# A gated cross-attention and ternary FFN layer: reordering the first batch, the border and ScalarE's queue

**Trace summary.** One profiled execution on the slowest core, in us unless ns is written; L12 is line 12 of the kernel. 1 busy time (PEld: TensorE's weight loads), 2 busy tenths in 40 slices (PEclk: granted clock), 3 DMA queues, 4 the chain that ended last, 5 costly groups with the idle time before them and its releaser, 6 DMA issues.

```text
span 1327.5 us, 29138 instructions
## 1 busy us (share of the span) xinstructions
PE 1257.5 (95%) x12579; PEld 979.8 (74%) x12579; DVE 752.0 (57%) x1326; ACT 542.9 (41%) x926; POOL 249.6 (19%) x239
## 2 busy tenths in 40 slices
PE   6999999999999999999999999999798989989985
PEld 6798989988889988898989898887344444444442
DVE  4255526535644653663555375356677777777773
ACT  3355454534343444243433434343244443444432
POOL 1001102101100100200111011022133333343321
PEclk9999999999999999999999999999899999999997
DMA  5143423332331222333234222524333444334432
GB/s 176 51 148 127 136 65 114 91 86 63 101 106 56 69 69 78 87 97 86 62 77 107 71 77 65 169 56 141 108 88 91 99 101 103 90 89 97 103 70 60
DMA packets 182384, 123.85 MB, mean 93 GB/s; under 512 B 123184, under 2 KB 148304, under 8 KB 182128
## 3 DMA queue, kind: packets, MB, share of 16 engines
q1 hardware_dynamic: 182256, 121.98, 33.5%
HBM read 79.87 MB, written 19.40 MB: 75 GB/s over the span
## 4 chain that ended last, share of the span: by engine, by line
PE 70%; DVE 16%; issue 5%; POOL 4%; ACT 4%; DMA 1%; SPq 0%; POOLq 0%; ACTq 0%; DVEq 0%
PE m_banks L1159 16%; PE m_banks L1160 15%; PE m_banks L1161 15%; PE bank L1254 7%; PE m_banks L1297 7%; DVE u L996 5%; DVE um L1000 4%; POOL uround L632 4%; PE bank L1230 3%; ACT sg L734 2%; PE m_banks L1369 2%; PE bank L1270 2%; DVE hs L977 1%; DVE h L976 1%; PE bank L1238 1%
## 5 line engine op out<-in xcount | busy, mean ns | idle before, releaser
L1159 PE MATMUL m_banks<-ctxT_hi,wkT_hi 128*128 128x362 f32 x512 | 172.2, 336 | 1.3 <-DVE ctxT_lo L875 1.3
L755 ACT ACTIVATE kT_qT<-m_banks,bias_col 128x361 f32<-128x361 f32 x128 | 72.0, 564 | 245.6 <-PE m_banks L1161 245.6
L1160 PE MATMUL m_banks<-ctxT_lo,wkT_hi 128*128 128x362 f32 x512 | 168.7, 330 | 0.0
L1161 PE MATMUL m_banks<-ctxT_hi,wkT_lo 128*128 128x362 f32 x512 | 168.6, 329 | 0.0
L1068 DVE SCALAR_TENSOR_TENSOR vones<-m_banks,maskT,bv_masked 128x512 f32<-128x512 f32 (+1 forms) x96 | 72.1, 751 | 167.8 <-PE m_banks L1161 167.8
L875 DVE TENSOR_TENSOR ctxT_lo<-bank,ctxT_hi 128x512 fp32r<-128x512 f32 (+1 forms) x96 | 63.4, 660 | 171.0 <-ACT ctxT_hi L660 170.8
L1159 PE MATMUL m_banks<-wvT_hi,ctxT_hi 128*128 128x512 f32 (+1 forms) x384 | 158.1, 412 | 0.8 <-ACT kmap L677 0.8
L570 POOL TENSOR_TENSOR bv_masked<-bv_bc,maskT 128x1536 f32<-128x1536 f32 x32 | 89.8, 2807 | 331.7 <-DVE vones L1068 324.2
L1160 PE MATMUL m_banks<-wvT_lo,ctxT_hi 128*128 128x512 f32 (+1 forms) x384 | 151.9, 395 | 0.0
L1161 PE MATMUL m_banks<-wvT_hi,ctxT_lo 128*128 128x512 f32 (+1 forms) x384 | 151.8, 395 | 0.0
L1396 PE MATMUL m_banks<-wgvT,hT 128*128 128x512 bf16 x544 | 127.3, 385 | 21.3 <-DMA hT<-hq 16.0
(11 more groups left out here) (140 smaller groups left out, 2146.8 us busy)
## 6 DMA issues: line engine op xcount, KB each, us to landing
ctx_nat<-in_ctx SPq DMA_DIRECT2D x32, 512.0 KB, 5.1
w_stage<-in_L_ffn_w_gv SPq DMA_DIRECT2D x32, 512.0 KB, 3.9
w_stage<-in_L_ffn_w_out SPq DMA_DIRECT2D x16, 512.0 KB, 4.3
ctx_nat<-in_ctx SPq DMA_DIRECT2D x32, 210.0 KB, 5.4
x_nat<-in_x SPq DMA_DIRECT2D x8, 800.0 KB
attn_scratch<-attn_sb SPq DMA_DIRECT2D x32, 200.0 KB, 3.9
attn_in<-attn_scratch SPq DMA_DIRECT2D x25, 256.0 KB, 2.9
x_in<-in_x SPq DMA_DIRECT2D x25, 256.0 KB, 3.2
```

What stands on the lines that cost most here:

```text
L755: nc.scalar.activation(kT[:, c, :], m_bank(("kt", r, c))[:, 0:SK], ACT.Identity, bias=bias_col[:, 1, c:c + 1]).then_inc(kt_ok, 1)
L1159: nc.tensor.matmul(out_, lh, rh, start=(k == 0), stop=False)
L1160: nc.tensor.matmul(out_, lh, rl, start=False, stop=False)
L1161: last = nc.tensor.matmul(out_, ll, rh, start=False, stop=(k == len(steps) - 1))
```

**Timings so far.**

| what | us |
|---|---|
| median of 3 runs (lowest, highest) | 1331.35 (1326.55, 1333.13) |
| the profiled execution's own time | 1329.26 |
| its span | 1327.5 |
| PE busy, 0 to 45 us (first batch) | 32.47 of 45 |
| PE busy, 45 to 915 us (the other batches) | 867.03 of 870 |
| PE busy, 915 to 985 us (border) | 59.20 of 70 |
| PE busy, 985 to 1310 us (tile loop) | 291.53 of 325 |
| PE busy, 1310 to 1327 us (end) | 7.22 of 17 |

**Task.**

```python
# x (32,100,512), ctx (32,361,512), H=512, NH=16 heads of HD=32, FD=64 features, hidden 2048
q = heads(layernorm(x), Wq, bq); k = heads(ctx, Wk, bk); v = heads(ctx, Wv, bv)
q_prime = relu(einsum('bhnd,fd->bhnf', q, Wqf))
k_prime = relu(einsum('bhnd,fd->bhnf', k, Wkf)) * mask
kv = einsum('bhnf,bhne->bhfe', k_prime, v)
out = einsum('bhmf,bhfe->bhme', q_prime, kv) / (einsum('bhmf,bhf->bhm', q_prime, k_prime.sum(2)) + 1e-8)
x = x + tanh(g_xattn) * (merge(out) @ Wo.T + bo)
y = layernorm(x); h = rmsnorm(y) * w_norm
value, gate = split(quant8(h) @ ternary(w_gv).T)
x = x + tanh(g_ffn) * (y + quant8(value * silu(gate)) @ ternary(w_out).T)
```

**Change tried.** Three places. First batch: Wk is loaded in quarters, the first ahead of the context, and each quarter's transpose stands between the keys; x and Wv are loaded ahead of the small tensors; Wv's, x's and Wq's transposes are spread around the mapped keys. Border: `project(1)` moves ahead of the last batch's mapped keys, the product of the gate pairs uses two bank pairs up to n = 9, and the reciprocals and attention rows of the last batch move behind the first products. Tile loop: on ScalarE `silu` 0 and 1 stand ahead of the two halves of `u_bf16`, and these ahead of `base_row` and `take_in`.

```diff
 (sync)
-                    load_weight("k", wk_ld)
+                    load_key_weight(0)          # rows m*P:(m+1)*P of Wk, own semaphore wk_ld[m]
                     load_ctx(0, 0)
+                    for m in range(1, KC):
+                        load_key_weight(m)
+                    load_x(0)
+                    load_weight("v", wv_ld)
                     (small tensors; load_x(0) and load_weight("v") stood behind them)
...
 (tensor, first batch)
-                    pe.wait_ge(wk_ld, 16)
-                    for m in range(KC):
-                        setup_weight("k", m, m)
...
                             for m in range(KC):
+                                if opening:
+                                    pe.wait_ge(setup_lo, m + 1)
                                 keys(g, r, m)
+                                if opening and m < 2:
+                                    setup_weight("k", m + 2, m + 2)
+                                if opening and m == 2:
+                                    setup_small()
...
                             if opening:
-                                setup_small()
+                                setup_mask()
                                 pe.wait_ge(wv_ld, 16)
+                                for m in range(2):
+                                    setup_weight("v", m, START_DONE + m)
+                                pe.wait_ge(setup_lo, START_DONE)
+                                pe.wait_ge(kt_ok, KC)
+                                mapped_keys(g, r, (0, 1))
                                 for m in range(KC):
                                     transpose_x(g, mode, m)
-                                    setup_weight("v", m, START_DONE + m)
-                                pe.wait_ge(setup_lo, START_DONE)
+                                    if m < 2:
+                                        setup_weight("v", m + 2, START_DONE + m + 2)
...
+                    setup_weight("k", 0, 0)
                     for j in range(NT):
                         transpose_ctx(0, "start", 0, j)
-                    pe.wait_ge(setup_lo, KC)
+                    setup_weight("k", 1, 1)
 (tensor, border)
                             if turns:
...
+                            else:
+                                project(1)
...
-                            if b >= B - 2:
+                            if b == B - 2:
                                 m_take(g, ("wo", r, 0))
-                                project(b - (B - 2))
+                                project(0)
...
-                        elif n < 6:
+                        elif n < 10:
                             pe.wait_ge(u_ok, n - 1)
-                        elif n == 6:
+                        elif n == 10:
                             pe.wait_ge(attn_ok, 4 * B)
 (scalar, first batch)
+                                if opening and c < 2:
+                                    setup_weight("k", c + 2, c + 2)
+                                if opening and c == 2:
+                                    setup_small()
+                                if opening and c == 0:
+                                    act.wait_ge(small_ld, 16 * SMALL_LOADS)
                                 act.wait_ge(kt_mm, b * KC + c + 1)
...
 (vector, border)
-                    for b in (B - 2, B - 1):
-                        if b == B - 1:
-                            products(0, 0)
-                            products(0, 1)
-                            residual_norm(2)
-                            products(0, 2)
-                            products(0, 3)
-                        reciprocals(b)
-                        for w in range(2):
-                            attn_rows(b, w)
+                    reciprocals(B - 2)
+                    for w in range(2):
+                        attn_rows(B - 2, w)
+                    products(0, 0)
+                    products(0, 1)
+                    residual_norm(2)
+                    products(0, 2)
+                    products(0, 3)
                     u_scale(0)
+                    products(1, 0)
+                    reciprocals(B - 1)
+                    products(1, 1)
                     scales(2)
-                    products(1, 0)
                     weighted(2)
-                    for j in range(1, JB - 1):
-                        products(1, j)
+                    products(1, 2)
                     rounded(2)
-                    products(1, JB - 1)
+                    products(1, 3)
                     u_scale(1)
+                    for w in range(2):
+                        attn_rows(B - 1, w)
 (scalar, tile loop)
                     for i in range(3, NTILE + 2):
-                        if active(i, 2):
-                            u_bf16(i - 2)
                         if active(i, 1):
                             silu(i - 1, 0)
+                        u_bf16(i - 2, 0)
+                        if active(i, 1):
+                            silu(i - 1, 1)
+                        u_bf16(i - 2, 1)
                         if active(i, 0):
                             base_row(i)
                         if active(i, -1):
                             take_in(i + 1)
                         if active(i, 1):
-                            for j in range(1, JB):
-                                silu(i - 1, j)
+                            silu(i - 1, 2)
+                            silu(i - 1, 3)
                         if active(i, 0):
                             h_bf16(i)
```

More of the change, by code:

```diff
@@ L179, in wo_bank @@
             def wo_bank(t):
-                return m_bank(("wo", GB - 2 + t, 0)) if t < 2 else bank[WO]
+                return m_bank(("wo", GB - 2, 0)) if t == 0 else bank[WO]
             def gv_pair(n):
-                first = (2, 4)[n % 2] if n < 6 else (6, 2, 4)[n % 3]
+                first = (2, 4)[n % 2] if n < 10 else (4, 6, 2)[n % 3]
                 return bank[first], bank[first + 1]
@@ L189, in flamingo_gated_layer @@
             ATTN_BANKS = (6, 7)
-            small_ld, bv_ld, wq_ld, wk_ld, wv_ld, wo_ld, x_ld = (sem(n) for n in (
-                "small_ld", "bv_ld", "wq_ld", "wk_ld", "wv_ld", "wo_ld", "x_ld"))
+            small_ld, bv_ld, wq_ld, wv_ld, wo_ld, x_ld = (sem(n) for n in (
+                "small_ld", "bv_ld", "wq_ld", "wv_ld", "wo_ld", "x_ld"))
+            wk_ld = [sem(f"wk_ld{m}") for m in range(KC)]
             ctx_ld = [sem(f"ctx_ld{i}") for i in range(2)]
@@ L275, in t_bank @@
                 if mode == "start":
-                    return bank[T_BANKS[(job[2] + NT) % 2]]
+                    return bank[T_BANKS[job[2]] if job[2] < 2 else M_BANKS[-1]]
                 return bank[T_BANKS[T_RING[mode].index(job) % 2]]
@@ L469, in load_first, with load_key_weight @@
                         load_gate_value(0)
-                    load_weight("k", wk_ld)
+                    def load_key_weight(m):
+                        sp.dma_start(w_nat["k"][:, m, :], a["L0_xattn_Wk"][m * P:(m + 1) * P, :]).then_inc(wk_ld[m], 16)
+                    load_key_weight(0)
                     load_ctx(0, 0)
+                    for m in range(1, KC):
+                        load_key_weight(m)
+                    load_x(0)
+                    load_weight("v", wv_ld)
                     for i, n in enumerate(("L0_xattn_Wqf", "L0_xattn_Wkf")):
@@ L479, in _ @@
                                      allow_slow_non_contiguous=True).then_inc(small_ld, 16)
-                    load_x(0)
                     sp.dma_start(bv_bc[:], a["L0_xattn_bv"].partition_broadcast(P)).then_inc(bv_ld, 16)
@@ L483, in _ @@
                     sp.dma_start(gates[:, 1:2], a["g_ffn"].partition_broadcast(P)).then_inc(bv_ld, 16)
-                    load_weight("v", wv_ld)
                     load_weight("q", wq_ld)
@@ L598, in front @@
                     def front(t):
-                        powers(t)
+                        if t != 2:
+                            powers(t)
                         if t + 1 < NTILE:
@@ L624, in _ @@
                     for i in range(2, NTILE + 2):
+                        if i == 2:
+                            powers(2)
                         if active(i, 2):
@@ L735, in silu, with u_bf16 @@
                                              scale=c1[:, t % UN:t % UN + 1]).then_inc(sg_ok, 1)
-                    def u_bf16(t):
-                        for w in range(2):
[L740 to L744, removed]
+                    def u_bf16(t, w):
+                        half = slice(w * HID // 2, (w + 1) * HID // 2)
+                        act.wait_ge(uround_ok, 2 * t + w + 1)
+                        if t:
+                            act.wait_ge(uT_ld[(t - 1) % 2], turned(t - 1, 2))
+                        nc.scalar.activation(uq[:, half], uround[:, half], ACT.Copy, bias=-ROUND).then_inc(uq_ok, 1)
                     def group(g, mode):
@@ L757, in group @@
                             if opening:
-                                setup_small()
```

(109 more changed lines are left out.)

**Estimate beforehand.** TensorE, busy 867 of 870 us between 45 and 915 us, was taken to bound the loop after the change. Border 8 + first batch 5 + loop 6 = 19 us, so 1331 becomes 1312 us; 8 in 10 between 1301 and 1323.

**After the run.** Run time went down by 1.2%.

The changed kernel takes 1312.78 us (median of 4 runs, 1310.08 to 1314.16) beside 1328.95 us of the kernel before (4 runs): a ratio of 0.9875, 95% interval 0.9847 to 0.9903, so 16.2 us less. The profiled execution took 1310.08 us, its span is 1308.4 us beside 1327.5 us before.

A forecast was written before the change was run, and what follows sets the result against it.

The forecast's parts named there:

- Border: At the border, products first and gate pairs over two bank pairs: most of 9.6 us of TensorE waits go, 8 us won.
- the 9.6 us: TensorE's border waits: 4.31 us behind the last batch's attention rows, 5.32 us behind a product held up by them.
- Loop: In the tile loop, silus ahead bring hT some 2 us sooner; net 0.3 us of 15.05 per tile, about 6 us.
- That `take_in` now holds the projection: In the tile loop, take_in comes roughly 0.8 us later and project, already waiting 0.37 us, moves with it.
- TensorE then bounds the loop: In the tile loop, TensorE sets the turn once its 1.10 us wait for hT goes; net 0.3 us per tile.
- First batch: In the first batch, a quarter of Wk then the context land first; keys begin about 5 us earlier, 5 us won.
- given back by the small tensors: In the first batch, small tensors behind x and Wv may hold the first keys' eviction; no separate size given.
- The strongest way to a slower kernel: In the loop, take_in slips over 2 us, turn 16.5 us, 32 us lost: 1350 us; slower by over 0.5%: chance 0.06.

**Why the prediction was right in its sum and wrong in its parts.**

The main cause of the measured 16 us is ScalarE's new order in the tile loop: put into the old kernel alone it wins 14.3 us (interval 0.9881 to 0.9921 of the time). The new first batch alone wins 3.3 us, the new border alone nothing (ratio 1.0003). The three add up to 16.6 us. The forecast of 1312 us met 1312.78 us, but its parts were 8 us for the border, 5 for the first batch and 6 for the loop: an error of 8 us in the border was made up, by luck, by one of the same size in the loop.

Border (forecast: the 9.6 us for which TensorE stood there go, 8 us won): wrong, and this is the step that failed. VectorE's new order did bring the products forward, and both old waits went or shrank. But the forecast followed only TensorE and VectorE. It did not follow the DMA queue, which issues in program order as well: there the store of the last batch's attention rows stood ahead of the first transposes of `uq`, which make the `uT` of TensorE's first output product. The change moved those rows behind the products, so the store came at 951.84 us and the transposes at 952.24 us, though `uq` was ready at 938.96 us; TensorE waited 10.21 us for them. Moving that one store behind the next tile's hT takes 13.1 us off the border and brings the whole kernel to 1297.86 us. Beside the kernel before, the border is then 7.8 us shorter: a gain of the size that was forecast was there, behind one line that the change left in its place. Not all of it is the waits that the forecast counted. They fell from 9.63 us to 4.44 us (3.21 and 1.23 us); a further 3.3 us, by an estimate from the rows, came from gate products that had run slower behind the old waits (eight in 3.48 and 3.59 us instead of 1.90 us), and the fifth projection now waits 1.1 us that it did not wait before.

Loop (forecast: hT comes 2 us sooner and the wait for it goes; `take_in`, ScalarE's copy of the attention rows that the projection needs, and so the projection come 0.8 us later; net 0.3 us a turn, 6 us): the mechanism was right, the size too small. The projection starts 8.22 us after the start of the gate products beside 7.45 us, 0.77 us later as forecast, and hT is hardly waited for (1.3 us over the loop, 26.8 us before). But the 0.8 us came out by luck: `take_in` itself starts only 0.46 us later, and the other 0.31 us are GpSimd's subtraction behind it, 1.58 us instead of 1.27, which the forecast had not counted. The term was mis-sized at two places. A turn became 14.56 us, 0.49 us less than 15.05: the stretch from projection to next gate product fell from 7.61 to 6.34 us, by 0.17 us more than the 1.10 us that the trace recorded as wait. And the forecast ended with the last turn. Behind the last projection the tiles still run through gate product, silu, product, rounding and transpose, and the new order wins there too: the end takes 45.5 us instead of 52.2, and 43.6 us with the new ScalarE order alone.

That `take_in` now holds the projection was forecast too. That TensorE then bounds the loop holds only in part: it still waits 1.15 us in each turn. The turn is a ring, 8.22 us from the gate products through ScalarE's queue, `take_in` and GpSimd's subtraction to the projection, and 6.34 us of TensorE's own work from there to the next gate products. With `take_in` two places further ahead the 1.15 us wait goes and the kernel takes 1303.3 us; the mean turn falls only from 14.59 to 14.19 us, since hT is waited for again. So, as far as this run shows, the ring through `take_in` is only some 0.4 us a turn longer than the next limit.

First batch (forecast: keys 5 us sooner, some of it given back by the small tensors, 5 us won): about right in size in the trace, where the keys come 5.3 us and the second batch's mapped keys 6.1 us sooner. What was given back inside came from another place: the third block of keys waited 2.72 us because VectorE's queue has x's row statistics ahead of the low part of the third quarter of the key weights, and x landed at 14.06 us. It was made up for by what the forecast did not count: behind the keys three waits of 1.7, 0.8 and 0.8 us gave way to three that come to 1.7 us, and the granted clock between 10 and 45 us was 1.00 instead of 0.90. Alone, the part won 3.3 us (0.8 to 5.2 by its interval), less than the 6 us that its trace shows at that point; the trace of that run has a stall of 2.38 us without a named releaser in the second batch, which was not explained.

The strongest way to a slower kernel (`take_in` over 2 us later, a turn of 16.5 us) did not come: within the turn `take_in` slipped by 0.46 us only.

**What to carry to other kernels.**

When work is moved on one engine, follow every queue that waits for it, the DMA queue too: a store that waits for the moved work holds all transfers that stand behind it, though their own data are ready. In a loop over tiles, look on each engine for an instruction that stands behind a wait it does not need; two silu activations in each turn, moved ahead of such waits, were worth 14 us here. And check a sum by its parts once the result is known: this one agreed to 1 us with two errors of 8 us in it.

**What the runs showed of the hardware that was not expected.**

VectorE and GpSimd slowed each other when both read two operands from SBUF, and the one that started second paid. In the changed kernel VectorE's instruction `h`, the normalized tile, starts at 1114.69 us and keeps its 0.74 us, and GpSimd's subtraction, started 0.28 us later, takes 1.58 us instead of 1.27. In the kernel with `take_in` sooner GpSimd's addition starts 0.13 us ahead and keeps its 1.28 us, and `h` takes 1.70 us. Each of the two traces shows this in all 21 turns in which the two overlap. The Trainium skill, page "SBUF — State Buffer", section "SBUF: two separate sides", says of the port pair that the two engines share that whichever operation starts first holds it for the whole instruction; these two traces agree in who pays. What the second one lost, 0.31 and 0.96 us, is less than what was left of the first one when it started, 0.46 and 1.15 us.

A long wait of TensorE cost more than itself. After the 10.21 us wait at the border the granted clock between 956 and 963 us was 0.57 of full speed, so mostly the lower of its two levels (1.2 GHz), and sixteen output products took 6.17 us beside 3.63 us in the loop. With the store of the last attention rows moved out of the way, so that this wait is gone, the granted clock between 926 and 960 us was 1.00. The kernel before paid in the same way behind its border waits of 4.31 and 5.32 us: at a granted clock of 0.57 (948 to 952 us) and 0.50 (957 to 961 us) eight gate products took 3.48 and 3.59 us instead of 1.90. The length of the wait alone does not tell what follows: behind 3.21 us of waiting at the border the granted clock was 0.71 in the changed kernel (938.7 to 943.5 us) and 1.00 with the store moved (938 to 948 us).
